# A recommender tower: tiles evicted ahead of the next ring copy, layer 3 on VectorE, layer weights loaded last

### What does this kernel compute?

```python
e = jnp.stack([tbl_0[ids[:, 0]], ..., tbl_26[ids[:, 26]]], axis=1)   # 512 x 27 x 128
z = jnp.einsum('bnd,bmd->bnm', e, e)   # the 351 entries below the diagonal are kept
h = jnp.concatenate([z, dense_ctx], axis=1)                # 512 x 367
h = jnp.maximum(h @ W_top1 + b_top1, 0.0)                  # 512 x 512
h = jnp.maximum(h @ W_top2 + b_top2, 0.0)                  # 512 x 256
y = h @ W_top3                                             # 512 x 1
```

### What was edited?

The order behind the table products is a new one. In it, a chunk's "T" stands ahead of the next chunk's "p", so that ScalarE evicts the turned tiles before the next ring copies; the last chunk's "p" stands behind "1" of the chunk before. Layer 2 is computed with the samples on the partitions, one product of 256 columns for each of four parts of h1. VectorE adds the bias, and a second operation takes the maximum with zero, multiplies by the weights of layer 3, and sums. The step "3" is gone, and each chunk has a store of its own. The layer weights are loaded behind table 11 instead of table 7. Furthermore the table products rotate over six banks instead of four, and each fill loads 59 instead of 64 columns, with half of the margins zeroed.

```diff
-    "ffffpggffffpT1ffff2pT31gg2gg3ffffpT12T3123"
+    "ffffpggffffTp1gg2ffffTp1g2gffffT1p2T12"
...
-    LAYERS_AFTER = 7
+    LAYERS_AFTER = WHOLE - 1
...
-    WIDE_BANKS = 4
+    WIDE_BANKS = 6
...
+        def h2_ps(c):
+
+            return mlp_bank(c, 0)[:, HALF:2 * HALF, :].rearrange("p a b -> p (a b)")
...
-            sp.wait_ge(y_copied, CHUNKS)
-            sp.dma_start(out.rearrange("(a b) o -> a (b o)", a=1), y_sb[:]).then_inc(y_out, 16)
-            sp.wait_ge(y_out, 16)
+            for c in range(CHUNKS):
+                sp.wait_ge(y_made, c + 1)
+                sp.dma_start(out[c * P:(c + 1) * P, :], y_sb[:, c:c + 1]).then_inc(y_out, 16)
+            sp.wait_ge(y_out, 16 * CHUNKS)
...
-                        last = nc.tensor.matmul(prod_ps[PAIR * QUAD * g:PAIR * QUAD * (g + 1), m, 0:PAIR * NF],
-                                                two.rearrange("d s i -> d (s i)"), two[:, :, 0:NF],
+                        rows_used = QUAD + NF
+                        last = nc.tensor.matmul(prod_ps[PAIR * QUAD * g:PAIR * QUAD * g + rows_used, m, 0:PAIR * NF],
+                                                two.rearrange("d s i -> d (s i)")[:, 0:rows_used], two[:, :, 0:NF],
...
-                pe.wait_ge(dve_h1, HALF * (c + 1))
-                for u in range(T2):
-                    for t in range(T1):
-                        if u == 0 and t >= HALF:
-                            pe.wait_ge(act_h1, HALF * c + t - HALF + 1)
-                        last = nc.tensor.matmul(h2_ps(c, u), w2_sb[:, t, u * P:(u + 1) * P], h1_sb[:, t, :],
-                                                start=(t == 0), stop=(t == T1 - 1))
-                    last.then_inc(layer2, 1)
...
+                for t in range(T1):
+                    if t < HALF:
+                        pe.wait_ge(dve_h1, HALF * (c + 1))
+                    else:
+                        pe.wait_ge(act_h1, HALF * c + t - HALF + 1)
+                    last = nc.tensor.matmul(h2_ps(c), h1_sb[:, t, :], w2_sb[:, t, :], start=(t == 0), stop=(t == T1 - 1))
+                last.then_inc(layer2, 1)
...
-            def layer3_(c):
-                dve.wait_ge(layer3, c + 1)
-                nc.vector.tensor_copy(y_sb[:, c * P:(c + 1) * P], y_ps(c)).then_inc(y_copied, 1)
...
+                dve.wait_ge(layer2, c + 1)
+                nc.vector.tensor_tensor(z_sb[:, 0, :], h2_ps(c), b2_sb[:], ALU.add).then_inc(biased, 1)
+                dve.wait_ge(biased, c + 1)
+                nc.vector.scalar_tensor_tensor(z_sb[:, 1, :], z_sb[:, 0, :], 0.0, w3_sb[:], ALU.max, ALU.mult,
+                                               accum_out=y_sb[:, c:c + 1]).then_inc(y_made, 1)
```

More of the change, by code:

```diff
@@ L35 @@
     "wwgwwgwwgwwgwwgwwgwwgwwgwwgwwgwwww"
-    "ffffpggffffpT1ffff2pT31gg2gg3ffffpT12T3123"
+    "ffffpggffffTp1gg2ffffTp1g2gffffT1p2T12"
 )
-STEPS = {"w": "whole", "g": "group", "f": "fill", "p": "pack", "T": "tiles", "1": "layer1", "2": "layer2",
-         "3": "layer3"}
+STEPS = {"w": "whole", "g": "group", "f": "fill", "p": "pack", "T": "tiles", "1": "layer1", "2": "layer2"}
 def slot_order(row_counts):
@@ L64, in dlrm_tower_kernel @@
     CHUNKS = B // P
-    T1, T2 = H1 // P, H2 // P
+    T1 = H1 // P
     SQ = P // QUAD
@@ L94, in dlrm_tower_kernel @@
     HALF = T1 // 2
-    assert HALF == T2 == 2 and NF <= QUAD and NF % 2 == 1
+    assert 2 * HALF * P == H1 and HALF * P == H2 and NF <= QUAD and NF % 2 == 1
     ACT_BLOCKS = 2
@@ L107, in dlrm_tower_kernel @@
         plan.append((STEPS[letter], divmod(n, 2) if letter == "w" else divmod(n, FILLS) if letter == "f" else n))
-    assert [ORDER.count(x) for x in "wgfpT123"] == [2 * WHOLE, len(GROUPS), FILLS * CHUNKS] + 5 * [CHUNKS]
+    assert [ORDER.count(x) for x in "wgfpT12"] == [2 * WHOLE, len(GROUPS), FILLS * CHUNKS] + 4 * [CHUNKS]
     turns = [(step, x[0] if step == "whole" else x) for step, x in plan
@@ L146, in dlrm_tower_kernel @@
         w2_sb = sb("w2_sb", [P, T1, H2])
-        w3_sb = sb("w3_sb", [P, T2])
+        w3_sb = sb("w3_sb", [P, H2])
         b1_sb = sb("b1_sb", [P, T1])
-        b2_sb = sb("b2_sb", [P, T2])
+        b2_sb = sb("b2_sb", [P, H2])
         h1_sb = sb("h1_sb", [P, T1, P])
-        h2_sb = sb("h2_sb", [P, T2, P])
-        y_sb = sb("y_sb", [1, B])
+        z_sb = sb("z_sb", [P, 2, H2])
+        y_sb = sb("y_sb", [P, CHUNKS])
         turned_ps = [psum(f"turned_ps{i}", [P, TG, P]) for i in range(2)]
@@ L216, in dlrm_tower_kernel @@
         layer2 = sem("layer2")
[L217 to L220, removed]
+        biased = sem("biased")
+        y_made = sem("y_made")
         y_out = sem("y_out")
@@ L273, in _ @@
                     sp.dma_start(w2_sb[:], w2.rearrange("(t p) n -> p t n", p=P)).then_inc(layer_in, 16)
-                    sp.dma_start(w3_sb[:], w3).then_inc(layer_in, 16)
+                    sp.dma_start(w3_sb[:], w3.to_broadcast([P, H2])).then_inc(layer_in, 16)
                     sp.dma_start(b1_sb[:], b1).then_inc(layer_in, 16)
-                    sp.dma_start(b2_sb[:], b2).then_inc(layer_in, 16)
+                    sp.dma_start(b2_sb[:], b2.to_broadcast([P, H2])).then_inc(layer_in, 16)
                     for t, (lo, hi) in enumerate(DENSE):
                         sp.dma_start(packed_t[PAIRS:KSIZE[t], t, :], dense[lo:hi, :]).then_inc(layer_in, 16)
-            sp.wait_ge(y_copied, CHUNKS)
-            sp.dma_start(out.rearrange("(a b) o -> a (b o)", a=1), y_sb[:]).then_inc(y_out, 16)
-            sp.wait_ge(y_out, 16)
+            for c in range(CHUNKS):
+                sp.wait_ge(y_made, c + 1)
+                sp.dma_start(out[c * P:(c + 1) * P, :], y_sb[:, c:c + 1]).then_inc(y_out, 16)
+            sp.wait_ge(y_out, 16 * CHUNKS)
         @block.gpsimd
@@ L372, in layer1_ @@
                 if c < CHUNKS - 1:
-                    wait(pe, act_h2, c)
-                    wait(pe, y_copied, c)
+                    wait(pe, biased, c)
                 else:
@@ L387, in layer2_ @@
             def layer2_(c):
-                pe.wait_ge(dve_h1, HALF * (c + 1))
-                for u in range(T2):
-                    for t in range(T1):
-                        if u == 0 and t >= HALF:
-                            pe.wait_ge(act_h1, HALF * c + t - HALF + 1)
-                        last = nc.tensor.matmul(h2_ps(c, u), w2_sb[:, t, u * P:(u + 1) * P], h1_sb[:, t, :],
-                                                start=(t == 0), stop=(t == T1 - 1))
-                    last.then_inc(layer2, 1)
-            def layer3_(c):
[L399 to L404, removed]
+                for t in range(T1):
[5 more added lines that the diff above has]
+                last.then_inc(layer2, 1)
             pe.wait_ge(ident_ready, 1)
             steps = {"whole": whole, "group": group, "fill": fill, "tiles": tiles,
-                     "layer1": layer1_, "layer2": layer2_, "layer3": layer3_}
+                     "layer1": layer1_, "layer2": layer2_}
             for step, x in plan:
@@ L446, in layer1_ @@
             def layer1_(c):
-                wait(dve, layer2, 2 * c)
+                wait(dve, layer2, c)
                 dve.wait_ge(layer1, 2 * c + 1)
@@ L454, in layer2_ @@
             def layer2_(c):
[L456 to L461, removed]
-                dve.wait_ge(layer3, c + 1)
-                nc.vector.tensor_copy(y_sb[:, c * P:(c + 1) * P], y_ps(c)).then_inc(y_copied, 1)
-            nc.vector.memset(rows_t[:, :, :, NF:QUAD], 0.0).then_inc(margins_zero, 1)
+                dve.wait_ge(layer2, c + 1)
[3 more added lines that the diff above has]
+                                               accum_out=y_sb[:, c:c + 1]).then_inc(y_made, 1)
+            nc.vector.memset(rows_t[:].rearrange("d c (b s) i -> d (c b) s i", s=PAIR)[:, :, 0, NF:QUAD], 0.0).then_inc(margins_zero, 1)
             dve.wait_ge(row_no_ready, 1)
@@ L570, in layer1_ @@
             def layer1_(c):
-                wait(act, layer2, 2 * c)
+                wait(act, layer2, c)
                 act.wait_ge(layer1, 2 * c + 2)
@@ L576, in layer1_ @@
                                          bias=b1_sb[:, t:t + 1]).then_inc(act_h1, 1)
[L578 to L582, removed]
             act.wait_ge(row_no_ready, 1)
@@ L590, in _ @@
                 onehots(k)
-            steps = {"whole": whole, "group": group, "pack": pack, "tiles": tiles, "layer1": layer1_, "layer2": layer2_}
+            steps = {"whole": whole, "group": group, "pack": pack, "tiles": tiles, "layer1": layer1_}
             for n, (step, x) in enumerate(plan):
@@ L626 @@
         "w1": w1, "w2": a["W_top2"],
-        "w3": np.ascontiguousarray(a["W_top3"].reshape(-1, P).T),
+        "w3": a["W_top3"].reshape(1, -1),
         "b1": np.ascontiguousarray(a["b_top1"].reshape(-1, P).T),
-        "b2": np.ascontiguousarray(a["b_top2"].reshape(-1, P).T),
+        "b2": a["b_top2"].reshape(1, -1),
         **{f"tbl_{f}": a[f"tbl_{f}"] for f in order[WHOLE:]},
```

### What did one profiled run look like?

One profiled execution on the slowest core, in us unless ns is written; L12 is line 12 of the kernel. 1 busy time (PEld: TensorE's weight loads), 2 busy tenths in 40 slices (PEclk: granted clock), 3 DMA queues, 4 the chain that ended last, 5 costly groups with the idle time before them and its releaser, 6 DMA issues. The chain is left out here.

```text
span 130.8 us, 2328 instructions
## 1 busy us (share of the span) xinstructions
PE 101.8 (78%) x952; PEld 88.0 (67%) x952; DVE 80.1 (61%) x79; ACT 69.8 (53%) x97; POOL 62.6 (48%) x67
## 2 busy tenths in 40 slices
PE   0069999995499999999795933999359994199992
PEld 0037788883478888888494923999259893199790
DVE  5499999999999999999006584101921106510120
ACT  4398999999796999995200806010331600601211
POOL 4788878778787787877787777200000000000000
PEclk9999999999769999999999995589967999756999
DMA  2899988699988641212122221100000000000000
GB/s 60 275 361 378 338 258 215 170 317 350 323 316 264 182 172 40 60 40 63 43 60 55 58 60 40 40 5 0 0 0 5 0 0 5 0 0 0 0 0 1
DMA packets 6924, 14.89 MB, mean 114 GB/s; under 512 B 1969, under 2 KB 2481, under 8 KB 6914
## 3 DMA queue, kind: packets, MB, share of 16 engines
q1 hardware_dynamic: 4994, 10.82, 25.5%
q0 software_dynamic: 1920, 3.94, 10.6%
HBM read 14.75 MB, written 0.00 MB: 113 GB/s over the span
## 5 line engine op out<-in xcount | busy, mean ns | idle before, releaser
L300 POOL DMA_INDIRECT rows<-in_tbl,ids_sb x60 | 61.8, 1030 | 19.1 <-issue 18.0
L485 DVE TENSOR_TENSOR onehot<-ids_wide,mlp_ps_dve 128x1536 fp32r<-128x1536 int32 x24 | 40.9, 1743 | 1.9 <-DMA ids_wide<-in_ids_whole 1.9
L327 PE MATMUL turned_ps<-onehot,table_hi 128*128 128x512 f32 x56 | 17.4, 436 | 7.8 <-ACT table_hi L536 7.8
L382 PE MATMUL mlp_ps_dve<-packed_t,w_sb 122*128 122x128 f32 (+1 forms) x36 | 8.7, 433 | 12.2 <-ACT packed_t L567 12.2
L356 PE MATMUL prod_ps<-rows_t 128*64 128x54 f32 x512 | 15.8, 223 | 2.7 <-DVE table_sb L433 1.4
L327 PEld LDWEIGHTS turned_ps<-onehot,table_hi 128*128 128x128 f32 x56 | 11.1, 208 | 10.0 <-issue 7.8
L545 ACT ACTIVATE distance<-ids_wide,minus_row_no 128x512 f32<-128x512 int32 x24 | 16.1, 721 | 3.3 <-DMA ids_wide<-in_ids_whole 3.2
L356 PEld LDWEIGHTS prod_ps<-rows_t 128*64 128x64 f32 x512 | 15.3, 138 | 3.7 <-issue 1.6
L382 PEld LDWEIGHTS mlp_ps_dve<-packed_t,w_sb 122*128 122x128 f32 (+1 forms) x36 | 7.9, 329 | 12.8 <-issue 8.2
L327 PE MATMUL turned_ps<-onehot,table_lo 128*128 128x512 f32 x56 | 16.3, 416 | 0.2 <-DVE table_lo L477 0.2
L415 ACT COPY packed<-table_sb 32x351 f32<-32x351 f32 x8 | 6.4, 794 | 19.0 <-DVE table_sb L437 12.1
(11 more groups left out here) (46 smaller groups left out, 104.7 us busy)
## 6 DMA issues: line engine op xcount, KB each, us to landing
table_sb<-in_tbl SPq DMA_DIRECT2D x12, 512.0 KB, 6.1
ids_wide<-in_ids_whole SPq DMA_DIRECT2D x12, 256.0 KB, 5.0
rows<-in_tbl,ids_sb POOLq DMA_INDIRECT x60, 3.7
w_sb<-in_w SPq DMA_DIRECT2D x1, 768.0 KB
w_sb<-in_w SPq DMA_DIRECT2D x1, 512.0 KB
packed_t<-in_dense SPq DMA_DIRECT2D x2, 10.0 KB
ids_sb<-in_ids SPq DMA_DIRECT2D x1, 30.0 KB, 1.6
w_sb<-in_w SPq DMA_DIRECT2D x1, 1.0 KB
```

The source lines that it names most:

```text
L300: nc.gpsimd.indirect_dma_start(out=rows[:, c % ROWBUFS, slot - WHOLE, :], out_offset=None, in_=tables[slot][:, :], in_offset=bass.Indirect ...
L327: last = nc.tensor.matmul(ps[:].rearrange("d a b -> d (a b)")[:, 0:B], part[:, k % PARTBUFS, b * P:(b + 1) * P], onehot[:, k % PARTBUFS, b ...
L382: last = nc.tensor.matmul(h1_ps(c, t), w1_sb[0:KSIZE[k], k, t * P:(t + 1) * P], packed_t[0:KSIZE[k], k, c * P:(c + 1) * P], start=(k == 0) ...
L485: nc.vector.tensor_tensor(onehot[:, k % PARTBUFS, blocks[0]:blocks[-1] + 1, :], ids_wide[:, k % TABLEBUFS, :].unsqueeze(1).to_broadcast(sh ...
```

### How fast was the old version?

| | before |
|---|---|
| median of 3 runs | 133.28 us (132.16 to 133.31) |
| profiled execution | 132.66 us, span 130.8 us |
| PE busy | 101.8 us, 78% of the span |
| DVE (VectorE) busy | 80.1 us, 61% |
| ACT (ScalarE) busy | 69.8 us, 53% |
| POOL (GpSimd) busy | 62.6 us, 48% |
| mean granted clock of PE | 0.919 |

### What was expected?

The prediction took the tail from the first fill on, with TensorE bound by hand-overs between engines, to decide the time: 133.3 - 10.2 - 3.5 - 2.0 + 1.0 + 1.5 + 0.5 = 120.6; it predicted 120.2 us, 117.0 to 124.0.

### Faster or slower?

The edit saved 5.6% of the run time.

The kernel takes 125.64 us after the change (124.89 to 126.05) against 133.25 us before (medians of four runs each): a ratio of 0.9441, 95% interval 0.937 to 0.9512. The profiled execution took 126.05 us, with a span of 124.2 us against 130.8. The time lies above the range of the prediction, 117.0 to 124.0.

A forecast was written before the change was run, and what follows sets the result against it.

The forecast's parts named there:

- The store: At the kernel's end: four narrow stores to 128 partitions were to end perhaps 0.5 us later than the single one.
- The late weights: In the table products, up to 64.5 us: moving the weights there was to change at most 1 us either way.
- The hand-overs: Ahead of layer 1 in the tail: with eviction first, three TensorE waits of 12.2 us were to shrink by 10.2 us.
- The clock: Layer 1 in the tail: shorter gaps were to leave 2.4 GHz, gaining 5.3 us, of which 3.5 was counted.
- Layer 3 on VectorE: In the tail: TensorE was to save about 1 us in the stream and 1 at the end; VectorE's operations added 1.0.
- The late last flips: Last chunk, flips behind layer 1 of the chunk before: its tiles were to wait some 1.5 us.

### Why was the prediction right in its direction and wrong in its time?

The main cause of the faster kernel is the order of steps, in which ScalarE evicts a chunk's turned tiles before it copies rings for the next chunk. With the order alone put into the old kernel it took 119.01 us against 132.2 us beside it; the whole change takes 125.64 us against 133.25. The other parts give back about half of what the order gains, and two of them account for that: the store and the late weights. The prediction failed by these two terms, not by the order.

- **The store, the step that failed most.** The prediction let four narrow stores to 128 partitions end "perhaps 0.5 us later than the single one", a size for which no row of the trace gave a reason. Measured, the span ends 7.29 us after the last value instead of 1.54, so this term was 5.8 us. With the values turned on TensorE and stored as four rows of 512 B the kernel took 120.52 us, 5.1 us less, and SyncE's wait fell from 6.6 to 0.9 us. With all four narrow stores issued at the end it took 125.11 and 126.2 us with a wait of 6.7 us, so the wait is no longer for four stores than for one. In the changed kernel the core's DMA engines were busy with the last store only within 117 to 118 us (a share of 0.08); for the rest of the wait, to 123.9 us, they show no work. That this rest is the confirmation of the writes is likely, but not shown. The Trainium skill, "DMA: Bandwidth & Descriptors", section "Anatomy of one DMA — SWDGE (gpsimd) path", says, of DMAs that GpSimd issues, that most of the fixed cost is the confirmation that the last byte has landed, slowest in HBM; these stores are issued by SyncE. The trace agrees in kind, since it shows a wait without DMA work, but the section's figure of about 2 us lies between the 0.9 and the 6.6 us seen here. The same page's "Specifications" say that the DMA engine does a read-modify-write for transfers below 512 B; no run here shows that step by itself.
- **The late weights, the second step that failed.** The prediction allowed them "at most 1 us either way", since TensorE ended only about 1 us behind VectorE. The first fill came 2.6 us later. With the weights behind table 7 again, all else as changed, the first fill came at 65.86 us instead of 68.23 and the kernel took 123.79 us, 1.9 us less by the medians. In the kernel before, with the weights early, TensorE stood still for 3.1 us up to 34.5 us, and this cost nothing in the end: it came to the seventh of ten groups of gathered rows at 44.4 us, as it did with the weights late (44.2). With the weights late, it lost time behind this group, from 44 to 55 us, with only a few tables left, and carried the loss into the fills. The prediction asked only what could be gained where the load had been, not what it would delay where it went.
- **The hand-overs: right.** TensorE's waits for ScalarE's evictions ahead of layer 1 were to shrink by 10.2 us; three of them went from 12.2 to 1.9 us, and a new one of 0.8 us stands ahead of the last layer 1.
- **The clock: right, with a part missed at the end.** The shorter waits were to leave TensorE's clock at 2.4 GHz in layer 1. Layer 1 of the first three chunks took 15.25 us before and 8.76 after (from first to last product, summed), 6.5 us less where 5.3 was worked out and 3.5 counted. But the last layer 1 took 4.54 us instead of 2.94, 1.6 us of it given back: TensorE idled 2.03 and 0.77 us around three transposes, and the granted clock was 0.50, the 1.2 GHz level, from 110 to 113 us. All four traces with the new order and without layer 3 on TensorE show this (4.54 to 5.46 us). With the order alone, layer 3 of the chunk before, 0.60 us of TensorE work, stands in that gap; the idle times are 1.60 and 0.24 us, the clock stays at 1.00 and the last layer 1 takes 2.92 us. That this work is what kept the clock up is argued from one trace; no run changed it alone.
- **Layer 3 on VectorE: no net gain seen.** It was to save about 2 us of TensorE's work and waits for two operations of 0.5 us each on VectorE; they took 0.42 and 0.43 us. Yet from the first fill to the last value the changed kernel takes 48.68 us and the order alone 49.71, and the four narrower fills (3.68 instead of 3.94 us each) account for all of that 1.0 us. By these sums, what layer 3 off TensorE saves is lost again ahead of and in the slower last layer 1.
- **The late last flips: about right.** The last chunk's flips now stand behind layer 1 of the chunk before, which was to cost 1.5 us; TensorE waits 2.0 us for the last ring copies.

From the order alone, 119.0 us, the store adds 5.1 and the weights 1.9, which makes 126.0 against 125.64 measured (medians beside which the kernel before took 132.2 to 133.25 us); what else was changed is within the spread of the runs. The middle of the prediction, 120.2 us, is close to the 120.52 us with the store put right, but by luck: the late weights, which the sum left out, stand against a clock and fills that gained more than counted.

### What carries over to other kernels?

When an engine evicts for one chunk and prepares the next, put the eviction on which the waiting engine depends first: here the new order alone was worth 13 us of 133, by its waits and by the clock that the shorter gaps left up. Before a result is laid out with one value on each partition, count the last store to the end of its wait, not to its issue. Before a load is moved, look at which transfers it will run beside in its new place. And small work that stands in a gap of TensorE may be worth keeping there: with 0.60 us of it the layer behind took 2.92 us, without it 4.54, though this was not tried by itself.

### What had not been expected of the hardware

- The last store of 128 single values was waited for 6.6 to 7.0 us in every run that had it, while one store of a 2 KB row from one partition, or of four rows of 512 B, took 0.9.
- In the run with the old order in the changed kernel, TensorE stood still within a fill, with no wait that the profile names:

```profile
108.06 0.37 SPq L277 DMA_DIRECT2D out_y<-y_sb  x1
...
108.59 3.45 PE L353 MATMUL prod_ps<-rows_t 128*59 128x54 f32 x119 [0.73 <-ACT rows_t L248]
...
114.60 0.34 PE L353 MATMUL prod_ps<-rows_t 128*59 128x54 f32 x1 [2.56 <-issue]
...
115.58 0.79 PE L353 MATMUL prod_ps<-rows_t 128*59 128x54 f32 x8 [0.64 <-issue]
```

  It went on 6.2 us after the issue of a narrow store had ended (108.43 to 114.60), about as long as such a store was waited for. Whether TensorE's instructions waited behind that store was not tried and stays open. It is not so behind every such store: in the changed kernel one was issued at 96.92 us, just behind the start of a fill, and that fill ran through (96.86, 3.68 us).
